# Transposing the attention output on VectorE instead of TensorE in a two-attention, mixture-of-experts layer

### What is the reference?

```python
def apply_rope(x, base=10000.0): ...      # rotates the two halves of each head
# attention block, x is (8, 512, 256), H = 16 heads of HD = 16
qkv = x @ Wqkv
q, k, v = jnp.split(qkv, 3, axis=-1)      # each reshaped to (b, t, H, HD)
q = apply_rope(q)
k = apply_rope(k)
q = q / jnp.sqrt(jnp.sum(q * q, axis=-1, keepdims=True) + 1e-06)
k = k / jnp.sqrt(jnp.sum(k * k, axis=-1, keepdims=True) + 1e-06)
attn = jnp.einsum('bthd,bshd->bhts', q, k) / math.sqrt(HD)
attn = jax.nn.softmax(attn, axis=-1)
out = jnp.einsum('bhts,bshd->bthd', attn, v).reshape(b, t, d)
return out @ Wo + bo

# FFN block: a second attention, then a mixture of 8 experts
x = x + _msa(_layernorm(x, ln1_w, ln1_b), w_qkv, w_proj)          # 16 heads, plain softmax
x = x + _moe_mlp(_layernorm(x, ln2_w, ln2_b), gate_w, gate_b, w1, w2)   # top-1 of 8 experts, hidden 1024

# whole
x = _layernorm(x + _L0_attn_ref(x, ...), axis=-1)
x = _layernorm(x + _L0_ffn_ref(x, ...), axis=-1)
```

### What was edited?

TensorE's transposes of the attention output are taken out with the two ScalarE copies around them. VectorE reads `pv_bank` itself and transposes it as 32x32 blocks into SBUF (`by_token`, task BT): within each block of 32 tokens a token is then a partition, and its head's elements lie along the free axis. VectorE takes the reciprocal of the sums and multiplies (DV) into one half of the 32 columns of `divided`, so that two groups are packed side by side; after each second group one more transposition of 32x32 blocks (PT) turns the packed pair back to `onT`, which the output projection reads. The rows of the output weights are put in the order of these pairs on the host. Output banks that TO and TP used go to the other tasks of that ring. In the first attention the output projection is placed earlier; the addition of the bias to the residual on GpSimd has a place of its own (RB); `onT`, `divided` and the expert output share or get buffers of their own.

```diff
@@ -64,39 +64,39 @@
     dict(T0=(-2, 2), T1=(-1, 2), qA=(0, 0), qB=(1, 3), mq=(3, 0), kA=(3, 3), kB=(5, 3),
          mk=(7, 0), V0=(8, 3), V1=(10, 3), NG0=(14, 1)))
 ATTENDED = (
-    dict(TO0=(7, 3), TO1=(11, 3), TO2=(15, 3)),
-    dict(NG1=(2, 2), NG2=(6, 0), TO0=(7, 3), NG3=(10, 1), TO1=(11, 0), TO2=(15, 3)))
+    dict(BT0=(5, 2), DV0=(5, 3), BT1=(9, 2), DV1=(9, 3), PT0=(10, 1), BT2=(13, 2), DV2=(13, 3)),
+    dict(NG1=(2, 2), BT0=(5, 2), DV0=(5, 3), NG2=(6, 0), BT1=(9, 2), DV1=(9, 3), NG3=(10, 1),
+         PT0=(10, 3), BT2=(13, 2), DV2=(13, 3)))
 FINISHED = (
-    dict(TO3=(2, 3), TP0=(4, 0), TP1=(6, 3), WO0=(9, 3), WO1=(10, 2), R1=(11, 1), N10=(12, 0),
-         N11=(12, 2), R2=(13, 1), N20=(14, 0), N21=(14, 2)),
-    dict(TO3=(2, 0), TP0=(3, 2), WO0=(4, 3), TP1=(5, 1), M0=(5, 2), WO1=(7, 0), R2=(7, 1),
+    dict(BT3=(1, 2), DV3=(1, 3), PT1=(2, 1), RB=(2, 3), WO0=(4, 3), WO1=(7, 2), R1=(10, 1),
+         N10=(11, 0), N11=(11, 2), R2=(13, 1), N20=(14, 0), N21=(14, 2)),
+    dict(BT3=(1, 2), DV3=(1, 3), PT1=(2, 1), WO0=(4, 3), M0=(5, 2), WO1=(7, 0), R2=(7, 1),
          N20=(8, 0), M1=(8, 0), HT0=(9, 3), N21=(10, 0), GT0=(11, 3), HT1=(13, 0), GT1=(13, 3),
          RT=(15, 0)))
 
 MIXED = (
-    dict(TO3=(2, 0), TP0=(3, 0), TP1=(3, 2), WO0=(4, 3), WO1=(5, 2), R1=(6, 1), N10=(6, 3),
-         N11=(7, 1), R2=(8, 0), N20=(8, 3), N21=(9, 1)),
-    dict(TO3=(2, 0), TP0=(3, 2), WO0=(4, 3), TP1=(5, 1), WO1=(7, 0), R1=(7, 3), N10=(9, 1),
-         N11=(12, 0), R2=(12, 2), N20=(13, 1), N21=(14, 3)))
+    dict(BT3=(1, 2), DV3=(1, 3), PT1=(2, 1), RB=(2, 2), WO0=(4, 3), WO1=(5, 2), R1=(6, 1),
+         N10=(6, 3), N11=(7, 1), R2=(8, 0), N20=(8, 3), N21=(9, 1)),
+    dict(BT3=(1, 2), DV3=(1, 3), PT1=(2, 1), RB=(2, 2), WO0=(4, 3), WO1=(7, 0), R1=(7, 3),
+         N10=(9, 1), N11=(12, 0), R2=(12, 2), N20=(13, 1), N21=(14, 3)))
...
-           dict(T1=0, qA=3, qB=3, kA=6, mq=6, kB=5, mk=3, V0=5, V1=6, NG1=0, TP0=2, R2=3,
+           dict(T1=0, qA=3, qB=3, kA=6, mq=6, kB=5, mk=3, V0=5, V1=6, NG1=0, R2=3,
             HT1=0, other=1),
...
-           dict(qA=3, qB=6, kA=6, kB=6, TO0=4, TO1=1, TO2=6, N20=2, N21=3, GT0=3, GT1=2,
-            RT=1, M0=5, M1=1, other=0),
+           dict(qA=3, qB=6, kA=6, kB=6, BT0=1, DV0=1, BT1=1, DV1=1, BT2=1, DV2=1, BT3=1, DV3=1,
+            PT0=1, PT1=1, N20=2, N21=3, GT0=3, GT1=2, RT=1, M0=5, M1=1, other=0),
...
-        probs, oT, v_aug, onT = carve(w2_space, [
+        probs, by_token, v_aug = carve(w2_space, [
             ("s j t", dict(s=PROBS, j=HEADS_AT_ONCE, t=T), FP32),
-            ("a t", dict(a=1, t=T), FP32),
-            ("s n", dict(s=2, n=TT * H * VS + VW - VS), FP32),
-            ("u t k c", dict(u=2, t=2, k=KD, c=P), FP32)])
-        turned_late = [space[:, :].rearrange("p (t k c) -> p t k c", t=2, k=KD)
-                       for space in (cos_sb, sin_sb)]
-        oT = oT[:, 0, :]
+            ("c e", dict(c=T // VW, e=VW), FP32),
+            ("s n", dict(s=2, n=TT * H * VS + VW - VS), FP32)])
+        hnT = [space[:, :].rearrange("p (t k c) -> p t k c", t=2, k=KD)
+               for space in (cos_sb, sin_sb)]
...
-        recip = sb("recip", [P, H])
-        on = sb("on", [P, TT, D])
+        recip = sb("recip", [P, T // VW])
+        divided = sb("divided", [P, T // VW, VW])
+        o_sb = divided[:, :, :].rearrange("p c e -> p (c e)").rearrange("p (s d) -> p s d", s=2)
+        onT = sb("onT", [P, 2, T])
...
                 if kt == 0:
-                    wait(pe, oT_ready, GROUPS * b + g)
+                    wait(pe, by_token_ready, GROUPS * b + g)
...
-                elif kind == "TO":
-
-                    pe.wait_ge(oT_ready, GROUPS * b + u + 1)
-                    for t in range(TT):
-                        last = nc.tensor.transpose(bank[:, t * P:(t + 1) * P],
-                                                   oT[:, t * P:(t + 1) * P], ident_sb[:, :])
...
-                elif kind == "TP":
-                    pe.wait_ge(*ring.empty(b, f"TO{GROUPS - 1}"))
+                elif kind == "WO":
+                    pe.wait_ge(onT_ready, 2 * b + 2)
                     for t in range(2):
                         for k in range(KD):
-                            at = (2 * t + k) * P
-                            last = nc.tensor.transpose(bank[:, at:at + P],
-                                                       on[:, 2 * u + t, k * P:(k + 1) * P],
-                                                       ident_sb[:, :])
-                elif kind == "WO":
-                    pe.wait_ge(*ring.empty(b, f"TP{u}"))
-                    for t in range(2):
-                        for k in range(KD):
-                            last = nc.tensor.matmul(bank[:, t * D:(t + 1) * D], turned_of(b, u)[:, t, k, :],
+                            at = (2 * u + t) * P
+                            last = nc.tensor.matmul(bank[:, t * D:(t + 1) * D], onT[:, k, at:at + P],
                                                     wo_sb[:, second(b), k, :],
...
-            task("TO3", LAST)
-            task("TP0", LAST)
-            task("TP1", LAST)
...
-            def group_out(b, g):
-                act.wait_ge(pv_done, QUADS * b + TT * (g + 1))
-                if g:
-                    act.wait_ge(*o_ring.full(b, f"TO{g - 1}"))
-                elif b:
-                    act.wait_ge(*o_ring.full(b - 1, f"TO{GROUPS - 1}"))
-                nc.scalar.activation(oT[:, :], pv_bank[:, :], ACT.Copy).then_inc(oT_ready, 1)
...
-                elif kind in ("TP", "HT"):
+                elif kind == "HT":
                     act.wait_ge(*o.full(b, name))
-                    if kind == "HT":
-                        act.wait_ge(*o.full(b, f"WO{u}"))
-                    elif b:
-                        act.wait_ge(*o.full(b - 1, f"GT{u}" if second(b - 1) else f"WO{u}"))
-                    if kind == "TP":
-                        if b == BATCH:
-                            act.wait_ge(*p.empty(LAST_A, "kB"))
-                        nc.scalar.activation(turned_of(b, u).rearrange("p t k c -> p (t k c)"),
-                                             o.bank(b, name)[:, :], ACT.Copy
-                                             ).then_inc(o.drain_sem(b, name), 1)
+                    if b > BATCH:
+                        act.wait_ge(*o.full(b - 1, f"GT{u}"))
                     else:
-                        rows = o.bank(b, name)[:, :].rearrange("p (t k c) -> p t k c", t=2, k=KD)
-                        for k in range(KD):
-                            op = nc.scalar.activation(turned_of(b, u)[:, :, k, :], rows[:, :, k, :],
-                                                      ACT.Identity, scale=ln_sb[:, 1, 0, k:k + 1],
-                                                      bias=ln_sb[:, 1, 1, k:k + 1])
-                        op.then_inc(o.drain_sem(b, name), 1)
+                        act.wait_ge(*p.empty(LAST_A, "kB"))
+                    rows = o.bank(b, name)[:, :].rearrange("p (t k c) -> p t k c", t=2, k=KD)
+                    for k in range(KD):
+                        op = nc.scalar.activation(hnT[u][:, :, k, :], rows[:, :, k, :],
+                                                  ACT.Identity, scale=ln_sb[:, 1, 0, k:k + 1],
+                                                  bias=ln_sb[:, 1, 1, k:k + 1])
+                    op.then_inc(o.drain_sem(b, name), 1)
...
-                elif kind == "TO":
-
-                    heads = o.bank(b, name)[:, :].rearrange("p (t j e) -> p t j e", t=TT, e=VW)
-                    own = recip[:, :].rearrange("p (t j) -> p t j", t=TT)
-                    dve.wait_ge(*o.full(b, name))
-                    if u or b:
-                        dve.wait_ge(*(o.empty(b, f"TO{u - 1}") if u else
-                                      o.empty(b - 1, f"TO{GROUPS - 1}")))
-                    stepping(ve.reciprocal(own, heads[:, :, :, HD]))
-                    if u == 0 and b:
-                        dve.wait_ge(*o.full(b - 1, "TP1"))
+                elif kind == "BT":
+
+                    dve.wait_ge(pv_done, QUADS * b + TT * (u + 1))
+                    wait(dve, divided_ready, GROUPS * b + u)
+                    ve.transpose(by_token[:, :, :].rearrange("p c e -> p (c e)"), pv_bank[:, :]
+                                 ).then_inc(by_token_ready, 1)
+                elif kind == "DV":
+
+                    dve.wait_ge(by_token_ready, GROUPS * b + u + 1)
+                    stepping(ve.reciprocal(recip[:, :], by_token[:, :, HD]))
+                    wait(dve, onT_ready, 2 * b + u // 2)
                     all_steps()
-                    dst = on[:, :, u * HEADS_AT_ONCE * HD:(u + 1) * HEADS_AT_ONCE * HD]
-                    ve.tensor_tensor(dst.rearrange("p t (j e) -> p t j e", e=HD),
-                                     heads[:, :, :, 0:HD],
-                                     own.unsqueeze(3).to_broadcast([P, TT, HEADS_AT_ONCE, HD]),
-                                     ALU.mult).then_inc(o.drain_sem(b, name), 1)
```

(42 more changed lines are left out.)

### What did one profiled run look like?

How to read it: one execution, slowest core, us unless ns; L and a number is a source line. 1 busy time by engine, 2 the same in 40 slices (tenths; PEclk the granted TensorE clock), 3 DMA queues, 4 the chain that set the end, 5 groups by cost and what they waited for, 6 DMA issues and landing times. The chain is left out here.

```text
span 1330.6 us, 20679 instructions
## 1 busy us (share of the span) xinstructions
PE 1246.4 (94%) x7046; PEld 667.2 (50%) x7046; DVE 794.9 (60%) x1876; ACT 913.1 (69%) x1634; POOL 239.8 (18%) x182
## 2 busy tenths in 40 slices
PE   5699999999999999999999999999886899999996
PEld 2233343343443333343434444434234899999995
DVE  5235465454563778787878787878672554444442
ACT  1488788788787766676766676766553577777775
POOL 3113212212221000102020202021101121222211
PEclk8799999999999999999999999999997999999999
DMA  5263242341333122214131313122739122111110
GB/s 166 70 159 102 96 143 65 111 131 61 127 124 117 62 87 73 73 42 112 49 112 49 112 49 106 55 80 66 242 125 281 39 68 60 49 57 55 54 53 4
DMA packets 102237, 122.58 MB, mean 92 GB/s; under 512 B 8882, under 2 KB 87986, under 8 KB 102131
## 3 DMA queue, kind: packets, MB, share of 16 engines
q1 hardware_dynamic: 79302, 89.12, 21.6%
q10 hardware_dynamic: 18400, 19.27, 4.6%
q0 software_dynamic: 4432, 12.87, 3.3%
HBM read 46.89 MB, written 24.27 MB: 53 GB/s over the span
## 5 line engine op out<-in xcount | busy, mean ns | idle before, releaser
L755 ACT ACTIVATE w_space<-bank 128x512 f32<-128x512 f32 x1024 | 560.2, 605 | 266.3 <-PE bank L514 256.3
L971 DVE TENSOR_REDUCE negm<-bank 128x1 f32<-128x512 f32 x512 | 333.6, 684 | 97.2 <-PE bank L546 94.7
L514 PE MATMUL bank<-w_space 96*128 96x512 bf16 (+1 forms) x1024 | 354.3, 385 | 30.7 <-DMA w_space<-work_space 14.1
L531 PE MATMUL bank<-w_space 128*32 128x512 f32 x2048 | 274.0, 607 | 0.2 <-ACT w_space L764 0.2
L514 PEld LDWEIGHTS bank<-w_space 96*128 96x128 bf16 (+1 forms) x1024 | 93.5, 99 | 303.7 <-ACT w_space L755 208.5
L546 PE MATMUL bank<-w_space 96*128 96x512 bf16 x512 | 196.5, 384 | 7.3 <-DVE negm L971 2.5
L707 PE MATMUL bank<-w_space,work_space 128*128 x624 | 141.0, 379 | 0.0
L577 PE MATMUL bank<-work_space,wqkv_sb 128*128 128x512 f32 x256 | 123.4, 607 | 7.4 <-DMA wqkv_sb<-in_w_qkv_dram 6.0
L707 PEld LDWEIGHTS bank<-w_space,work_space 128*128 128x128 f32 x624 | 115.6, 190 | 14.1
L1405 POOL TENSOR_TENSOR work_space<-w_space,work_space 128x1024 bf16<-128x1024 f32 x32 | 68.3, 2134 | 294.7 <-ACT work_space L806 174.9
L1454 POOL DMA_INDIRECT out_dram<-o_space,work_space x39 | 58.0, 1486 | 205.6 <-DVE o_space L1338 194.6
(11 more groups left out here) (162 smaller groups left out, 1369.5 us busy)
## 6 DMA issues: line engine op xcount, KB each, us to landing
w_space<-work_space SPq DMA_DIRECT2D x372, 128.0 KB
w_space<-in_w_dram SPq DMA_DIRECT2D x14, 1024.0 KB, 14.5
work_space<-rows_dram SPq DMA_DIRECT2D x39, 256.5 KB, 2.6
work_space<-in_x_t_dram ACTq DMA_DIRECT2D x8, 512.0 KB, 3.7
work_space<-in_x_dram ACTq DMA_DIRECT2D x8, 512.0 KB
x_dram<-xo SPq DMA_DIRECT2D x16, 256.0 KB, 4.2
h_dram<-row_sb SPq DMA_DIRECT2D x16, 256.0 KB, 2.3
work_space<-h_dram ACTq DMA_DIRECT2D x8, 512.0 KB, 4.0
```

Source lines behind the costliest of these rows:

```text
L514: nc.tensor.matmul(bank[:, :], k_stack[0:rows, b % 2, HEADS_AT_ONCE * g + j, kt * P:(kt + 1) * P], q_stack[0:rows, b % 2, HEADS_AT_ONCE * ...
L531: last = nc.tensor.matmul(pv_bank[VW * j:VW * (j + 1), :], v_aug[:, 1 - b % 2, at:at + VW], probs[:, q % PROBS, j, :], start=(kt == 0), st ...
L755: nc.scalar.activation(probs[:, q % PROBS, j, :], st_bank(b, c)[0][:, :], ACT.Exp, scale=SCALE).then_inc(exps, 1)
L971: ve.tensor_reduce(negm[:, c // TT, c % TT:c % TT + 1], mx_ring.bank(b, (g, c))[:, :], axis=AX.X, op=ALU.max, negate=True).then_inc(mx_rin ...
```

### How long did it take before?

| | |
|---|---|
| time, median of 3 executions | 1334.63 us (1333.2 to 1339.06) |
| profiled execution's own time | 1332.45 us |
| its span in the profile | 1330.6 us |
| granted TensorE clock, mean over the span | 0.981 of full speed |
| TensorE (PE) busy | 1246.4 us, 94% of the span |
| TensorE weight loads (PEld) busy | 667.2 us, 50% |
| VectorE (DVE) busy | 794.9 us, 60% |
| ScalarE (ACT) busy | 913.1 us, 69% |
| GpSimd (POOL) busy | 239.8 us, 18% |

### What did the forecast say?

TensorE was taken to bound both attention phases; of 28 and 26 us freed there, 24 and 14 were forecast as won: 1334.6 - 24 - 14, about 1297 us, range 1280 to 1326.

### What happened to the run time?

Slower: a run takes 0.59% more time than it did.

The changed kernel took 1342.01 us (median of 8 executions, 1337.63 to 1348.62) against 1333.69 us of the kernel before (8 executions): ratio 1.0059, 95% interval 1.0035 to 1.0084. A gain of 38 us was forecast. The profiled execution took 1338.89 us, its span is 1337.1 us.

What follows compares the result with a forecast made beforehand.

Steps and rivals of the forecast that it cites:

- TensorE's transposes were put at 28 us there: First attention: 24 transposes a pass, 16.2 us of 240 (6.7%), are 28 us over about 420 us; 24 forecast as won.
- half idle: First attention: VectorE, busy 29.7 of 60 us, takes the added transposes (4 us a pass) at almost no cost.
- a wait of the next product of probabilities and values: First attention: the only cost named for VectorE's added work is that the next group's values product waits for it.
- TensorE's transposes were put at 26 us there: Second attention: 24 transposes a pass, 15.8 us of 300 (5.3%), are 26 us over about 500 us; 14 forecast as won.
- VectorE forecast at 92% of a pass: Second attention: VectorE goes from 54.3 to 58.3 us in a pass that TensorE alone could shorten to 63.2 us.
- its bursts reaching TensorE: Second attention: row maxima feed two PSUM banks that TensorE needs back at once, so every VectorE burst reaches TensorE.
- TensorE's 24 transposes at their busy time: Both attentions: the transposes' busy time, 28 and 26 us, 54 us in all, is counted as on the path.
- TensorE sets the pace: Both attentions: TensorE, busy 58.4 and 59.1 of 60 us, is the bound, so work taken from it is on the path.
- 0.67 assumed: Both attentions: a VectorE block transposition of 128x512 is priced like the copy out of PSUM, 0.67 us, 4 us a pass.
- the strongest way to a slower kernel: A float32 block transposition takes 1.35 us; VectorE, at 62.4 us a pass, limits the second attention, losing 40 us; time 1350 us.
- the 0.10 given to a slower kernel: Whole kernel: chance 0.10 that the change makes it slower by over 0.5%.
- ScalarE's six copies are off the path: Both attentions: ScalarE loses six copies a pass, which are off the path, so no gain is counted for them.

### Why was the prediction wrong: 38 us forecast, 8 us lost?

**The main cause.** The changed kernel is 0.6% slower (1342.0 against 1333.7 us, ratio 1.0059, interval 1.0035 to 1.0084) because VectorE, which does its tasks in a fixed order, became late for what TensorE waits for, in two ways. TensorE's work fell by 2.62 us a pass in both attentions, and its waits for VectorE's products rose by 2.86 us a pass in the first and 3.58 in the second.

**First attention: the places, not the transpositions.** TensorE's transposes were put at 28 us there and 24 of them forecast as won, since VectorE is half idle; the first attention took 415.5 us against 415.9, nothing won. The step that failed was to read "half idle" as "free", but for a wait of the next product of probabilities and values: that wait did not grow in this attention, and what matters is when VectorE reaches each task. The change also moved the output projection five and three quads earlier, and the prediction didn't look at that. VectorE now makes its addition and moments just ahead of the sum of squares (L1042) for which TensorE's head-sum matmul (L575) waits:

```profile
212.35 0.69 DVE L1106 TENSOR_TENSOR xo<-bank,work_space 128x512 f32<-128x512 f32 x1 [2.41 <-PE bank L597]
...
213.07 0.75 DVE L1026 BATCH_NORM_STATS2 stats<-xo 128x6 f32<-128x256 f32 x2
...
214.03 0.66 DVE L1042 TENSOR_TENSOR work_space<-work_space 128x512 f32<-128x512 f32 x1
...
214.84 1.10 PE L575 MATMUL bank<-work_space,head_sum_sb 128*128 128x512 f32 x2 [0.34 <-DVE work_space L1042]
```

The sum of squares runs at 214.0 us, behind 1.7 us of the projection's work, and TensorE idles for it, 1.4 us a pass. The first norm runs beside a GpSimd operation and takes 1.8 us longer, which makes the copy of V late, another 1.6 us a pass (last section). Behind the late sum of squares the whole chain of the next batch's q and k (sum, norm, splits, GpSimd's low part, stack copies) is later: the low part of q starts at 32.5 us into the pass instead of 29.2, that of k at 39.6 instead of 38.1. GpSimd's operation for that of k takes 2.2 us, and the first score of the next pass comes 9 to 10 us behind it. That adds up to 51 to 52 us, the length of a pass, so it is likely that removing one of the two waits alone can't shorten the pass. With the output projection and the norms put back at their old places, the first packed pair's transposition four chunks later and all six transpositions kept, both waits went (0.02 us a pass each), a pass fell from 51.6 to 48.6 us and the kernel to 1324.6 us, faster than before (ratio 0.9932, 0.9912 to 0.9951). With the transpositions cut from 0.71 to 0.21 us, but at the changed places, the first attention stayed slow (420.6 us, at most 5 of them from stretches of lower clock). And the six transpositions added to the kernel before cost nothing in its first attention (51.37 us a pass, 51.38 before). That much is settled: it is the places. Of the moved tasks the first norm alone, put five chunks later, changed nothing (1341.9 us); the output projection was not moved back by itself, so how much of it is the projection's is open.

**Second attention: VectorE's bursts.** TensorE's transposes were put at 26 us there and 14 of them forecast as won; the second attention took 5.4 us more. The warning was there (VectorE forecast at 92% of a pass, its bursts reaching TensorE), but the step that failed is its price: it was set at half of the gain, without a row for it, and it was more than all of it, 3.58 us of added waits a pass against 2.62 us of work saved. Cut from 0.71 to 0.21 us in the changed kernel, the six transpositions gave back 1.4 us a pass, for 3.0 us less of VectorE's work. Added to the kernel before they cost 3.3 us a pass and 21 us in all, but about 2.0 us of that is TensorE waiting for the output bank that they hold longer, a wait that the changed kernel doesn't have, so this run overstates their price. With the short ones the pass was still 68.2 us against 68.6 before: of 2.6 us that TensorE no longer works, 0.4 are left. So 2.2 of the 3.58 us don't come from the length of the transpositions, and their cause stays open; 1.3 of them stand ahead of the row maxima and 0.6 ahead of NG, the transposition of the maxima split into bf16 parts. A possible reason, which was only read from the quads and not tried alone, is that TensorE's transposes gave VectorE time to catch up with the row maxima, which have two banks only. Where the quad has no VectorE burst, the pass wins the transposes' 0.44 us (quads 2, 5, 7, 11 and 15); in quads 0, 6, 8, 10 and 14 it loses 0.2 to 1.1 us. Quad 14 of a pass, VectorE's order and TensorE's NG (L589):

```profile
730.50 0.71 DVE L1077 STREAM_TRANSPOSE w_space<-bank 128x512 f32<-128x512 f32 x1
...
731.72 0.17 DVE L948 TENSOR_TENSOR neg_parts<-neg_rest,neg_parts 128x16 bf16<-128x16 f32 x1
731.81 0.68 DVE L926 TENSOR_REDUCE negm<-bank 128x1 f32<-128x512 f32 x1
732.41 0.24 DVE L1082 RECIPROCAL recip<-w_space 128x16 f32<-128x16 f32 x1
732.76 0.42 DVE L1086 TENSOR_TENSOR divided<-w_space,recip 128x256 f32<-128x256 f32 x1
733.10 0.68 DVE L926 TENSOR_REDUCE negm<-bank 128x1 f32<-128x512 f32 x1
733.70 0.17 DVE L1136 TENSOR_TENSOR logits<-bank,gate_b_sb 128x16 f32<-128x16 f32 x1
...
733.92 0.24 PE L589 MATMUL bank<-ident_bf,neg_parts 128*48 128x128 bf16 x1 [1.50 <-DVE logits L1136]
```

NG needs the split maxima (L948) and the output bank, which the gate's addition (L1136) frees. The split is done at 731.9 us; the bank comes at 733.9, since the division (L1082, L1086) and two maxima stand between, and the transposition ahead of all. In the kernel before nothing stands between the split and the gate's addition but two maxima. With the division put three chunks later, quads 10 and 14 took 0.65 and 0.69 us less and three others gave most of it back: the steady pass fell by 0.14 us. So the place of the division isn't the cause by itself. How much of the 3.58 us is load and how much is place isn't settled.

**The term that was mis-sized from the start.** The prediction took TensorE's 24 transposes at their busy time, 3.5 to 3.6 us a pass, 54 us in all. But in the trace a matmul's record reaches past the start of the next one, and busy time counts this overlap. By the starts, four transposes take 0.44 us, not 0.60:

```profile
702.71 0.38 PE L546 MATMUL bank<-w_space 96*128 96x512 bf16 x1
702.93 0.60 PE L601 MATMUL bank<-ident_sb,w_space 128*128 128x128 f32 x4
703.37 0.38 PE L514 MATMUL bank<-w_space 99*128 99x512 bf16 x1
```

From 702.93 to 703.37 us is what they hold up: 0.109 us each, 2.62 us a pass, 42 us in all. The largest possible gain was 42 us, not 54. Done twice in the kernel before, they cost 29 us: the full 2.62 us a pass in the second attention, but 1.31 in the first, where the waits ahead of scores, for ScalarE's exponentials, shrank by 1.3 us. So "TensorE is busy 58 of 60 us" was not the same as "TensorE sets the pace" in the first attention.

**What was right.** A block transposition takes 0.71 us against 0.67 assumed, so the strongest way to a slower kernel that was named, a transposition of 1.35 us, did not happen; the kernel became slower in another way, and the 0.10 given to a slower kernel stood for the wrong reason. That ScalarE's six copies are off the path was not tried by itself; with them gone its busy time fell by 44 us and it idled longer ahead of its exponentials, 314.6 us against 266.3.

Two smaller sizes were off as well. The second attention was taken as 500 us with passes of 66.7 us, from 72 transposes counted in 300 us; by the starts of its scores it is 547.0 us with passes of 68.64. And the strongest way to a slower kernel doesn't follow from its own sum: 62.4 us of VectorE's work is less than the 63.2 us that it gives TensorE's pass, so a loss of 5 us a pass had no term behind it.

### What carries over to other kernels?

Before work is moved to an engine with idle time, follow that engine's order: find what others wait for, and look what the moved tasks, and all tasks whose places change with them, will stand in front of. The spacing of starts, not busy time, is what a pipelined matmul costs, and the time that a busy engine gives up is worth only what the next chain (here 39.6 us, GpSimd's 2.2 us and 9 to 10 us until the first score) leaves of it. Change places and work in separate steps: here the same work took 17 us less with the neighbouring tasks at their old places.

### What did the hardware show beyond that?

A VectorE operation from SBUF to SBUF can stand still for a whole GpSimd operation. In the changed kernel the first norm's operation (L1034, 128x256) took 0.86 us on average and up to 2.2 us, against 0.40 before. Here it is (two of them, 2.55 us, merged) beside GpSimd's low part, with the V copy (L1068) and the second V product (L582), which waits for that copy, behind it:

```profile
233.19 2.55 DVE L1034 TENSOR_SCALAR xo<-xo,mv,rstd 128x256 f32<-128x256 f32 x2
233.35 2.24 POOL L1367 TENSOR_TENSOR work_space<-w_space,work_space 128x1024 bf16<-128x1024 f32 x1 [5.06 <-DVE work_space L975]
...
238.42 0.66 DVE L1068 COPY w_space<-bank 128x512 f32<-128x512 f32 x1
...
239.14 1.13 PE L582 MATMUL bank<-wqkv_sb,work_space 128*128 128x256 f32 x4 [1.35 <-DVE w_space L1068]
```

The second of VectorE's two starts 0.15 us after GpSimd's, and both end within 0.2 us of 235.6 us. Not every operation that reads SBUF is held: the moments' statistics (L1026) took 0.41 to 0.43 us beside the same GpSimd operation in the second attention, as elsewhere. With the tasks at their old places, which keeps the two apart, the norm's operation takes 0.41 us again:

```profile
L1034 DVE TENSOR_SCALAR xo<-xo,mv,rstd 128x256 f32<-128x256 f32 x20 | 7.3, 408 | 0.0
```

The Trainium skill, page "SBUF — State Buffer", section "SBUF: two separate sides", says that VectorE, when it runs in a two-port performance mode (or with two SBUF inputs against a GpSimd operation that reads SBUF), shares a pair of ports with GpSimd under an exclusive lock: whichever starts first holds it for the whole instruction, and "the other fully blocks". The trace agrees, with 2.2 us against 0.4 for the one that started second. The block transposition out of PSUM took 0.72 us while GpSimd's low part was running, as long as elsewhere. The wait ahead of V that follows is 1.6 us a pass, but moving the norm alone removed it without shortening the kernel (1341.9 us), so this collision by itself was not what held the first attention.
